# Attention products accumulated in a score bank, a fourth bank for the maximum pass, and a three-part divisor sum

**Profile.** How to read it: one execution, slowest core, us unless ns; L and a number is a source line. 1 busy time by engine, 2 the same in 40 slices (tenths; PEclk the granted TensorE clock), 3 DMA queues, 4 the chain that set the end, 5 groups by cost and what they waited for, 6 DMA issues and landing times.

```text
span 246.1 us, 3654 instructions; the slowest of 8 cores (242.5 to 246.1 us)
## 1 busy us (share of the span) xinstructions
PE 225.0 (91%) x1252; PEld 130.8 (53%) x1252; DVE 178.6 (73%) x323; ACT 119.8 (49%) x222; POOL 129.5 (53%) x87
## 2 busy tenths in 40 slices
PE   8678999999997999999999999999999948899880
PEld 8555788636535628765566536653744612373230
DVE  2494997998867932696459924980999998749962
ACT  2084366905908924786177404930862826000724
POOL 5146222994795996795538982699493130200000
PEclk9959999999999989999999999999999979999998
DMA  5590000002000041020332000001201001000034
GB/s 152 114 237 27 0 1 2 3 1 64 3 3 0 3 129 43 3 66 1 106 112 65 17 27 3 2 12 32 67 1 45 3 1 43 0 3 0 33 136 173
DMA packets 8258, 10.64 MB, mean 43 GB/s; under 512 B 2672, under 2 KB 4144, under 8 KB 8240
## 3 DMA queue, kind: packets, MB, share of 16 engines
q1 hardware_dynamic: 8240, 10.41, 14.7%
HBM read 8.22 MB, written 2.13 MB: 42 GB/s over the span
## 4 chain that ended last, share of the span: by engine, by line
PE 63%; POOL 13%; ACT 9%; issue 8%; DMA 4%; DVE 2%; SPq 1%; ACTq 0%; POOLq 0%; DVEq 0%
PE PV L925 14%; PE R L728 9%; POOL psum_p L415 9%; PE S L902 7%; PE R L884 6%; PE S L904 4%; ACT prob L996 4%; PE S L728 3%; PE R L803 3%; PE S L906 3%; DMA xin<-in_x_dram 2%; PE R L854 2%; PE S L854 2%; POOL psum_p L421 2%; DMA prob<-in_wqkv_dram 2%
## 5 line engine op out<-in xcount | busy, mean ns | idle before, releaser
L1128 DVE TENSOR_REDUCE mx<-R 128x1 f32<-128x512 f32 x116 | 70.7, 681 | 16.2 <-PE R L884 16.2
L996 ACT ACTIVATE prob<-S 128x512 f32<-128x512 f32 x128 | 67.9, 612 | 20.2 <-PE S L910 18.4
L925 PE MATMUL PV<-prob,V 128*64 128x512 f32 x256 | 58.6, 610 | 0.0
L415 POOL TENSOR_TENSOR psum_p<-psum_p,prob 128x1024 f32<-128x1024 f32 x23 | 56.4, 2451 | 1.6
L904 PE MATMUL S<-q_hi,k_lo 64*128 64x512 f32 x128 | 51.9, 417 | 0.0
L884 PE MATMUL R<-k_hi,q_hi 64*128 64x512 f32 x116 | 51.5, 455 | 0.0
L902 PE MATMUL S<-q_hi,kd_hi 64*128 64x512 f32 x96 | 38.1, 408 | 1.9 <-ACT prob L996 1.9
L925 PEld LDWEIGHTS PV<-prob,V 128*64 128x64 f32 x256 | 18.4, 140 | 35.6 <-issue 33.5
L906 PE MATMUL S<-q_lo,kd_hi 64*128 64x512 f32 x96 | 36.8, 395 | 0.0
L415 POOL TENSOR_TENSOR psum_p<-prob 128x1024 f32<-128x1024 f32 x8 | 19.4, 2426 | 23.9 <-ACT prob L996 23.9
L884 PEld LDWEIGHTS R<-k_hi,q_hi 64*128 64x128 f32 x116 | 20.9, 184 | 12.3 <-DVE mx L1128 9.3
(11 more groups left out here) (201 smaller groups left out, 368.9 us busy)
## 6 DMA issues: line engine op xcount, KB each, us to landing
ex_early<-in_experts_dram SPq DMA_DIRECT2D x6, 384.0 KB, 3.5
rz<-z_dram SPq DMA_DIRECT2D x14, 128.0 KB, 2.9
out_dram<-prob SPq DMA_DIRECT2D x6, 256.0 KB, 2.1
xin<-in_x_dram SPq DMA_DIRECT2D x4, 256.0 KB, 4.3
x<-in_x_dram SPq DMA_DIRECT2D x4, 256.0 KB, 6.5
V<-in_experts_dram SPq DMA_DIRECT2D x2, 384.0 KB, 3.3
prob<-in_wqkv_dram SPq DMA_DIRECT2D x4, 128.0 KB, 4.2
zc<-zrow SPq DMA_DIRECT2D x28, 1.0 KB, 1.7
```

The costliest lines, as they stand in the source:

```text
L415: ops.tensor_tensor(acc, first_in, prob[:, s % PBUF, :, :], ALU.add).then_inc(added_by, 1)
L925: last = nc.tensor.matmul(PV[own(a), :], V[:, i, b // NH, kt, a * D:a * D + D], prob[:, s % PBUF, a, :], start=(kt == 0), stop=(kt == KT - 1))
L996: nc.scalar.activation(prob[:, s % PBUF, a, :], s_bank(n), ACT.Exp, scale=D ** -0.5).then_inc(exp_done, 1)
L1128: nc.vector.reduce_max(mx[:, g % 2, nh, QT * a + q:QT * a + q + 1], place(("fill", 0, number)), AX.X).then_inc(max_read, 1)
```

**Starting point.**

| | before |
|---|---|
| two runs | 248.32 and 309.24 us (median 278.78) |
| profiled execution | 247.94 us |
| span of its slowest core | 246.1 us |
| spans of the eight cores | 242.5 to 246.1 us |
| TensorE busy | 225.0 us (91%) |
| VectorE busy | 178.6 us (73%) |
| GpSimd busy | 129.5 us (53%) |
| ScalarE busy | 119.8 us (49%) |
| chain that ended last | TensorE 63%, GpSimd 13%, ScalarE 9%, issue 8%, DMA 4%, VectorE 2% |

**Task.**

```python
# x: (16, 256, 32, 32) float32; 4 heads of 64 channels; n = 32 * 32 = 1024 positions
xn = group_norm(x, 32 groups) * gn_w + gn_b
q, k, v = split(einsum('oc,bchw->bohw', qkv_w, xn) + qkv_b, 3)
attn = softmax(einsum('bhdm,bhdn->bhmn', q, k) / sqrt(64), axis=-1)
x = x + einsum('oc,bchw->bohw', proj_w, einsum('bhmn,bhdn->bhdm', attn, v)) + proj_b

rw = sigmoid(mean(x, (2, 3)) @ router_w.T + router_b)          # (16, 8)
W = einsum('be,eoihw->boihw', rw, experts)                     # for w1, w2, w3
out = relu(bn(conv1x1(x, W1)))                                 # 256 -> 64
out = relu(bn(conv3x3(out, W2)))                               # 64 -> 64
out = relu(bn(conv1x1(out, W3)) + x)                           # 64 -> 256
```

**Patch.**

`PV` is gone: the products with V of a block go to the first bank of a pair of `S`, the pairs alternate by block, and the freed bank becomes a fourth one for the fills. The second key tile of a block now waits until the result of the block before has been saved. In the last block the divisors come from three parts that TensorE adds in its own accumulation (`psum_d`, `psum_p` and the last probability tile), with no merge, and stand after seven of the eight steps of the products with V instead of five. The last of the eight results is made and stored in two halves. The lists of the order of the work are rearranged, among them who adds which tile and who merges which block.

```diff
-S_BANKS, R_BANKS = 4, 3
+S_BANKS, R_BANKS = 4, 4
...
-LAST_Z_AT = 5
+LAST_Z_AT = 7
...
 SIDE = (
-    {0: [("pv", 0, 0), ("gna", 1, 0)], 1: [("z", 0, 0), ("gnb", 1, 0), ("pv", 0, 1)], 2: [("pv", 0, 2), ("qk", 1, 0), ("v", 1, 0), ("qk", 1, 1),
-     ("qk", 1, 2), ("qk", 1, 3), ("v", 1, 1), ("z", 0, 1), ("v", 1, 2)], 3: [("z", 0, 2), ("qk", 1, 4), ("v", 1, 3), ("pv", 0, 3), ("v", 1, 4),
-     ("v", 1, 5), ("v", 1, 6), ("z", 0, 3), ("v", 1, 7)]},
-    {0: [("proj", 0, 0), ("qk", 1, 5), ("qk", 1, 6), ("proj", 0, 1), ("pv", 1, 0), ("proj", 0, 2), ("z", 1, 0)], 1: [("proj", 0, 3),
+    {0: [("pv", 0, 0), ("gna", 1, 0)], 1: [("z", 0, 0), ("gnb", 1, 0), ("pv", 0, 1)], 2: [("pv", 0, 2), ("qk", 1, 0), ("qk", 1, 1), ("v", 1, 0),
+     ("qk", 1, 2), ("qk", 1, 3), ("v", 1, 1), ("z", 0, 1), ("v", 1, 2)], 3: [("z", 0, 2), ("qk", 1, 4), ("v", 1, 3), ("v", 1, 4), ("pv", 0, 3),
+     ("v", 1, 5), ("v", 1, 6), ("v", 1, 7), ("z", 0, 3)]},
+    {0: [("proj", 0, 0), ("qk", 1, 5), ("qk", 1, 6), ("pv", 1, 0), ("proj", 0, 1), ("proj", 0, 2), ("z", 1, 0)], 1: [("proj", 0, 3),
...
-    {0: [(13, "recip", 0, 3), (16, "proj", 0, 0), (16, "add", 1, 3), (16, "qk", 1, 5), (16, "proj", 0, 1), (16, "kd", 1, 6),
-     (16, "proj", 0, 2)], 1: [(16, "recip", 1, 0), (16, "proj", 0, 3), (16, "qk", 1, 7), (16, "router", 0, 0), (16, "add", 1, 12)],
-     2: [(14, "gates", 0, 0), (14, "recip", 1, 1), (16, "mixe", 0, 0), (16, "add", 1, 22), (16, "mixe", 0, 1)], 3: [(3, "mixe", 0, 2),
-     (12, "mixe", 0, 3), (13, "mixe", 0, 4), (13, "mixe", 0, 5), (13, "add", 1, 23), (14, "merge", 1, 2), (15, "mixe", 0, 6),
-     (15, "mixe", 0, 7), (16, "add", 1, 25), (16, "sumo", 1, 0), (16, "add", 1, 27), (16, "recip", 1, 2), (16, "add", 1, 28),
-     (16, "add", 1, 30), (16, "add", 1, 31), (16, "merge", 1, 3)], 4: [(0, "rlast", 1, 0), (0, "rlast", 1, 1), (0, "nlast", 1, 0),
-     (0, "base", 1, 0), (0, "sumo", 1, 1), (0, "sumo", 1, 2), (0, "nlast", 1, 1), (0, "osum", 1, 0), (0, "proj", 1, 0), (0, "plast", 1, 0),
-     (0, "router", 1, 0), (0, "plast", 1, 1), (0, "gates", 1, 0), (0, "mixl", 1, 0), (0, "mixl", 1, 1), (0, "proj", 1, 1), (0, "mixl", 1, 2),
-     (0, "mixl", 1, 3), (0, "conv3", 0, 0), (0, "conv3", 0, 1), (0, "conv3", 0, 2), (0, "conv3", 0, 3), (0, "mixl", 1, 4), (0, "mixl", 1, 5),
-     (0, "conv3", 1, 0), (0, "conv3", 1, 1), (0, "conv3", 1, 2), (0, "conv3", 1, 3)]},
...
+    {0: [(13, "recip", 0, 3), (16, "add", 1, 3), (16, "qk", 1, 4), (16, "proj", 0, 0), (16, "qk", 1, 5), (16, "proj", 0, 1), (16, "kd", 1, 6),
+     (16, "proj", 0, 2)], 1: [(16, "proj", 0, 3), (16, "recip", 1, 0), (16, "qk", 1, 7), (16, "router", 0, 0), (16, "add", 1, 15),
+     (16, "merge", 1, 1)], 2: [(10, "sumo", 1, 0), (14, "gates", 0, 0), (14, "recip", 1, 1), (16, "mixe", 0, 0), (16, "mixe", 0, 1),
+     (16, "add", 1, 22)], 3: [(3, "mixe", 0, 2), (12, "mixe", 0, 3), (13, "mixe", 0, 4), (13, "mixe", 0, 5), (13, "add", 1, 23),
+     (15, "mixe", 0, 6), (15, "mixe", 0, 7), (16, "add", 1, 25), (16, "recip", 1, 2), (16, "add", 1, 26), (16, "add", 1, 28)],
+     4: [(0, "sumo", 1, 1), (0, "rlast", 1, 0), (0, "base", 1, 0), (0, "rlast", 1, 1), (0, "nlast", 1, 0), (0, "sumo", 1, 2),
+     (0, "nlast", 1, 1), (0, "osum", 1, 0), (0, "proj", 1, 0), (0, "plast", 1, 0), (0, "router", 1, 0), (0, "plast", 1, 1), (0, "gates", 1, 0),
+     (0, "mixl", 1, 0), (0, "mixl", 1, 1), (0, "proj", 1, 1), (0, "mixl", 1, 2), (0, "mixl", 1, 3), (0, "conv3", 0, 0), (0, "conv3", 0, 1),
+     (0, "conv3", 0, 2), (0, "conv3", 0, 3), (0, "mixl", 1, 4), (0, "mixl", 1, 5), (0, "conv3", 1, 0), (0, "conv3", 1, 1), (0, "conv3", 1, 2),
+     (0, "conv3", 1, 3)]},
 )
...
-DVE_TILES = ((5, 7), (0, 1, 6, 7), (3, 5), (3, 5, 6, 7), (0, 3), (1, 4), (3, 6, 7), (0, 1, 3, 4, 6, 7))
-POOL_TILES = tuple(tuple(kt for kt in range(8) if kt not in mine) for mine in DVE_TILES)
-MERGE = ("pool", "pool", "pool", "pool", "pool", "pool", "dve", "dve")
+DVE_TILES = ((5, 7), (0, 4, 6, 7), (3, 5), (1, 3, 5, 6, 7), (0, 3), (2, 7), (4, 6, 7), (0, 1, 2, 4))
+
+ALONE = {7: 7}
+POOL_TILES = tuple(tuple(kt for kt in range(8) if kt not in mine and kt != ALONE.get(g)) for g, mine in enumerate(DVE_TILES))
+MERGE = ("pool", "pool", "pool", "pool", "pool", "dve", "pool", "none")
...
-        def s_bank(n):
-            return S[:, n % S_BANKS, :]
+        def s_bank(g, kt, a):
+
+            return S[:, 2 * ((g + kt) % 2) + a, :]
+
+        def pv_bank(g):
+
+            return S[:, 2 * (g % 2), :]
 
...
+        def parts_of(i, f):
+
+            return (slice(0, HALF // 2), slice(HALF // 2, HALF)) if (i, f) == (B - 1, 3) else (slice(0, HALF),)
+
...
+        LAST_PV = 2 * ((BLOCKS * B - 1) % 2)
...
-                    pe.wait_ge(block_summed, BLOCKS * i + f + 1)
+                    g = BLOCKS * i + f
                     if (i, f) == (B - 1, BLOCKS - 1):
-                        for a in range(2):
-                            last = nc.tensor.matmul(bank[own(a), :], ones[:, 0:D], psum_p[:, f % 2, a, :], start=True, stop=True)
+                        pe.wait_ge(dve_added, added(DVE_TILES, KT * g + DVE_TILES[g][-1]))
+                        pe.wait_ge(pool_added, added(POOL_TILES, KT * g + POOL_TILES[g][-1]))
+                        pe.wait_ge(exp_done, 2 * STEPS * B)
+                        parts = (psum_d[:, :, :], psum_p[:, f % 2, :, :], prob[:, ALONE[g], :, :])
+                        for n, part in enumerate(parts):
+                            for a in range(2):
+                                last = nc.tensor.matmul(bank[own(a), :], ones[:, 0:D], part[:, a, :], start=(n == 0), stop=(n == len(parts) - 1))
                     else:
+                        pe.wait_ge(block_summed, g + 1)
                         for g in range(4):
                             last = nc.tensor.matmul(bank[32 * g:32 * g + 32, 0:HALF // 2], ones[:, 0:32],
...
-                n = 2 * (STEPS * i + s) + a
+                g = BLOCKS * i + b
+                before = 2 * (STEPS * i + s) + a - (2 if kt == 0 else 6 if kt == 1 else 4)
                 whole = kt < WHOLE
                 if part == 0:
-                    wait(pe, exp_done, n + 1 - S_BANKS)
+                    wait(pe, exp_done, before + 1)
+                    if kt == 1 and a == 0:
+                        wait(pe, o_saved, g)
                     if kt == 0:
                         pe.wait_ge(qk_lo, lows(i, 4 * p + (3 if hf else 1)))
                     elif kt in (WHOLE, KT // NH):
                 keys = slice(kt * P, kt * P + P)
...
-                if s == 0 and i == 0:
-                    released(*at_entry["PV", 0])
                 if kt == 0:
-                    wait(pe, o_saved, BLOCKS * i + b)
+                    pe.wait_ge(exp_done, 2 * (STEPS * i + s + KT - 2) + 1)
                 for a in range(2):
                     pe.wait_ge(exp_done, 2 * (STEPS * i + s) + a + 1)
-                    last = nc.tensor.matmul(PV[own(a), :], V[:, i, b // NH, kt, a * D:a * D + D], prob[:, s % PBUF, a, :],
+                    last = nc.tensor.matmul(pv_bank(BLOCKS * i + b)[own(a), :], V[:, i, b // NH, kt, a * D:a * D + D], prob[:, s % PBUF, a, :],
                                             start=(kt == 0), stop=(kt == KT - 1))
                 last.then_inc(pv_done, 1)
...
             def save_o(i, b):
 
                 act.wait_ge(pv_done, STEPS * i + KT * b + KT)
-                nc.scalar.activation(o[:, i, b // NH, px(b % NH)], PV[:, :], ACT.Copy).then_inc(o_saved, 1)
+                nc.scalar.activation(o[:, i, b // NH, px(b % NH)], pv_bank(BLOCKS * i + b), ACT.Copy).then_inc(o_saved, 1)
...
-                    act.wait_ge(read["conv3"], 4 * i + f + 1)
-                    nc.scalar.activation(result(i, f), result(i, f), ACT.Relu, bias=bn_c[:, 2 + oc:3 + oc]).then_inc(y_ready, 1)
+                    for n, part in enumerate(parts_of(i, f)):
+                        act.wait_ge(read["conv3"], 4 * i + f + 1 + n)
+                        nc.scalar.activation(result(i, f)[:, part], result(i, f)[:, part], ACT.Relu, bias=bn_c[:, 2 + oc:3 + oc]).then_inc(y_ready, 1)
...
-                    nc.vector.scalar_tensor_tensor(out=result(i, f), in0=bank, scalar=bn_s[:, 2 + oc:3 + oc],
-                                                   in1=xs[i][:, oc, px(hf)], op0=ALU.mult, op1=ALU.add).then_inc(read["conv3"], 1)
+                    for part in parts_of(i, f):
+                        nc.vector.scalar_tensor_tensor(out=result(i, f)[:, part], in0=bank[:, part], scalar=bn_s[:, 2 + oc:3 + oc],
+                                                       in1=xs[i][:, oc, px(hf)][:, part], op0=ALU.mult, op1=ALU.add).then_inc(read["conv3"], 1)
```

More of the change, by code:

```diff
@@ L104 @@
 )
[L108 to L112, removed]
+PROLOGUE = [("qk", 0), ("qk", 1), ("qk", 2), ("fills", 0), ("v", 0), ("fills", 1), ("qk", 3), ("fills", 2), ("fills", 3), ("qk", 4),
+            ("fills", 4), ("fills", 5), ("v", 1), ("v", 2), ("v", 3), ("qk", 5), ("qk", 6), ("fills", 6), ("v", 4), ("fills", 7),
```

(73 more changed lines are left out.)

**Estimate beforehand.** VectorE's maxima were taken to set the pace of score phases. The terms 1.0 + 1.1 + 1.0 + 1.2 - 0.4 + 0.3 + 0.6 gave 4.8 us, taken as 4 off the 248.3 us run: 244.3 us, range 240.5 to 248.5.

**After the run.** Change in run time: -3.2%.

The kernel takes 240.39 us (median of 11 runs, 238.91 to 241.35) against 247.88 us before (10 runs): 7.5 us less by these medians. The ratio is 0.968 (95% interval 0.966 to 0.970), or 7.9 us less; it compares undisturbed runs alone, without the 309.24 us of the first table and about half of the runs after, in which the cores of one die had a lower clock than the others. The forecast was 244.3 us, 4 us less; the sign was right, the size was about half of what came, and the time lies just under the low end of the range.

What follows compares the result with a forecast made beforehand.

Steps and rivals of the forecast that it cites:

- A fourth bank cannot shorten that: Score phases: VectorE's sixteen maxima need about 9.7 us a block, whatever the number of fill banks.
- 0.15 us a block for the fill ahead: TensorE one fill further ahead, products with V slightly earlier: 0.15 us in each of seven blocks, about 1 us.
- Sharing a score bank costs little: Block changes: the next block's first key tile, about 1 us in two lanes, covers the 0.6 us save.
- The merges of the tile sums in blocks 4 and 6: GpSimd in the chain: one merge moved to VectorE saves 1.1 us, one addition removed before the other saves 1 us.
- The first convolution starts about 1.2 us earlier: Last block: VectorE loses the merge ahead of the last mixing products, so the convolution starts about 1.2 us earlier.
- a third of a chance and 0.6 us: First convolution: a shorter gap may keep the clock up, about halving its 3.42 us; counted at a third, 0.6 us.
- 0.4 us worse: Last block's divisors: later merge and 1.26 us wait vanish, but products grow from 4 to 12 records, 1.7 us more.
- Halving the last result saves 0.3 us: End of the kernel: making the last result in two halves saves 0.3 us.
- The route to "slower": Second key tile waits for the save every block, 0.8 us lost seven times, gains hidden behind VectorE: about 252 us.

Runs made afterwards that it cites:

- the group norm's entries: Kernel before with the bank changes plus three list entries: norm's second sum read one maximum earlier, second block's tile additions reshared; 245.14 us, ratio 0.995.
- the banks alone: Kernel before with products with V in a score bank, four fill banks and the save moved earlier, other lists as before; 248.18 us, ratio 1.009.

**Why the prediction had the sign and half the size.**

The cause of the 7.5 us is two things of about equal weight, the fourth fill bank with the lists arranged around it and the order of work in the last block, and a small one, the last store. With the fourth bank taken from the fills alone the kernel lost 3.7 us (ratio to the kernel before 0.983, interval 0.979 to 0.987, instead of 0.968). The last block's part alone (merges off VectorE, mixing products earlier, divisors from three parts), on the kernel before, gained 2.7 us (0.989, 0.986 to 0.992). The last result in one piece cost 1.1 us (0.973, 0.969 to 0.977). These are 7.5 of the 7.8 us that the ratio makes of 246 us. The agreement is partly luck, as the parts depend on their surroundings: put back into the finished kernel, the old order of VectorE's work in the last block cost 5.2 us, and put into the kernel before with the group norm's entries alone, the banks brought 1.2 us. So some 2.5 us of the bank's 3.7 belong to the bank and the other rearranged lists together, and which list brings them was not tested. The forecast had 1.0, 1.4 and 0.3 us for the three parts.

- **"A fourth bank cannot shorten that", with 0.15 us a block for the fill ahead: the step that failed.** It was right that VectorE sets the pace of a score phase, whatever the number of fill banks: thirteen maxima take 7.87 us with three banks and with four. But TensorE does not need the maxima to begin the products with V, only the banks for its last fills. With one bank more it leaves the score phase one maximum earlier, 8.08 instead of 8.69 us after the start of the first one. I saw that fill ahead and gave it 0.15 us a block, without a row for it; it is a whole 0.6 us in each of the first two blocks, about 1 us in the third, and the projections of the next image, which use the same banks, gain as well. The seventh block gains 0.6 us too, but the eighth, which waits for VectorE's mixing, loses it again (16.9 and 11.8 us with three banks, 16.3 and 12.4 with four and the last result in one piece). TensorE's weight loads for the fills waited 9.3 us for VectorE's maxima before and 5.4 us after; that wait stood in the page (line before, then after; the wait is the last number):

```profile
L884 PEld LDWEIGHTS R<-k_hi,q_hi 64*128 64x128 f32 x116 | 20.9, 184 | 12.3 <-DVE mx L1128 9.3
...
L904 PEld LDWEIGHTS R<-k_hi,q_hi 64*128 64x128 f32 x119 | 21.3, 185 | 8.1 <-DVE mx L1149 5.4
```

- **"Sharing a score bank costs little": right for the kernel after, wrong as a statement on the bank.** I looked only at the save of a block's result, 0.6 us, which has to come before the next block's second key tile, and it is covered where ScalarE is free. With the banks alone the kernel was slower (ratio 1.009, 1.004 to 1.014), as in the third block ScalarE reached the save only at 75.7 us on the slowest core, behind a group norm whose three small GpSimd operations took 1.2 us each. They took as long in the kernel before, where they stand in the chain that ended last (from 70.98 us). With the norm's second sum read one maximum earlier and the second block's tile sums shared out anew, they took 0.2 us, the save was done as soon as its products were (at 73.05 us), and the ratio was 0.995 (0.993 to 0.998). The sharing has a second wait, which I had at nothing: the first product with V waits for the seventh tile's exponential, 1.54 us in that run. The forecast did not price these entries of the lists; they make the bank pay.

- **The merges of the tile sums in blocks 4 and 6: smaller than said.** The merge that moved to VectorE was put at 1.1 us, and block 6 became 0.4 us shorter; the GpSimd addition that went was put at 1.0 us, and block 4 became 1.0 us shorter, but 0.6 us of that came with the banks alone. Neither was run alone.

- **"The first convolution starts about 1.2 us earlier": the mechanism right, the size too small.** Counted from the last block's first score it starts 2.0 us earlier on the slowest cores, at 10.7 instead of 12.7 us: 1.2 us are the merge that VectorE no longer makes, the rest is the second mixing product, now ahead of an addition instead of behind it, so that the third no longer waits 0.5 us for it, and faster mixing. Then TensorE's clock. Before the change all eight cores ran the convolution behind a gap of 3.2 us or more in 2.5 to 3.7 us; after it, behind a gap of 1.2 to 1.6 us and 0.64 us of divisor products, four of them ran it in 1.94 us, four in 3.0 to 3.6. The granted clock in the convolution is 1.00 on a core of the first kind and 0.52 on the slowest, so nearly all of it at 1.2 instead of 2.4 GHz. With a gap of 0.6 us or less (the last block alone) and of 0.7 to 1.3 us (three fill banks) all eight kept the high level, with the last result in one piece, behind 1.0 to 1.6 us, six did, with 4.9 us or more none. I had given this a third of a chance and 0.6 us; half of the cores got it, but not the slowest one (3.58 us), whose time is the kernel's.

- **"0.4 us worse" for the divisors**, summed from three parts without a merge, was right: the products with V and the divisor products take 9.8 instead of 9.4 us.

- **"Halving the last result saves 0.3 us": too small by a store.** I counted the two engines only. The last store lands in 2.1 us as halves of 128 KB instead of 3.1 us as one of 256 KB, and from VectorE's start on the last result to the end it takes 4.3 us instead of 5.1. Size alone is not the reason, as the 256 KB stores ahead land in 2.1 to 2.2 us; the reason stays open.

- **The route to "slower"**, the second key tile waiting for the save in every block, is real, but in one block instead of seven: with the banks alone the third block takes 27.5 instead of 26.2 us by most cores and 30.1 on the slowest. Its sum was off as well: 0.8 us lost seven times is 5.6 us, which makes 253.9 and not about 252 us.

**What to carry to other kernels.**

A buffer more in front of a saturated engine does not speed that engine up, but it lets the engine that feeds it leave one step earlier; where the feeder has other work behind, that is a whole step each time, so count it as one, unless that work waits for the saturated engine too, as in the last block here. When two buffers become one, look for the slowest moment at which its reader can come, not for the typical one, and move what stands ahead of it first. The last transfer of a kernel is on the path from issue to landing: its landing counts, not only the engines ahead of it.

**What the hardware showed that I had not expected.**

In these traces VectorE's additions and mixing products and GpSimd's additions stop one another for about a whole instruction. GpSimd's 128x2 operations take 0.19 us alone and 1.18 us each while VectorE runs additions of 1.2 us, one step for each addition. A mixing product takes 1.02 us alone; two of them take 4.05 us beside one GpSimd merge that began during the first, and 6.13 us beside two GpSimd additions, the first begun ahead of them. A GpSimd merge of 2.39 us becomes 3.07 us where VectorE was first. The Trainium skill's page "SBUF — State Buffer", section "Who interferes with whom", states that a VectorE instruction with two inputs in SBUF contends with a GpSimd instruction that reads SBUF, and that the order of issue decides who blocks. The trace agrees: the merge that began 0.16 us after a mixing product takes 0.68 us more than alone, near the 0.86 us that were left of that product. So a merge moved from one to the other is not priced by its own duration: it also changes who begins first in the next 5 us, which was 2.1 us in the mixing products here.
